# A gated cross-attention block on one core: gates loaded from ScalarE's queue, x placed by TensorE, low parts moved to GpSimd

## The chip, the cores and the metric

The kernel runs on one core of a Trainium2 chip. The metric is the device time of one execution in microseconds (us). The engines are TensorE (PE; PEld are its weight loads), VectorE (DVE), ScalarE (ACT), GpSimd (POOL) and SyncE (SP, which only issues loads and stores here). They run side by side and wait for each other on semaphores.

## The reference

There are 8 batches of 128 tokens with 512 features. Each goes through an attention over a context and then through a feed-forward part with a low-rank routed branch:

```python
def attention(key, value, query):
    sim = einsum('ncs,nds->ncd', key, query) * 128 ** -0.5
    return einsum('ncd,nds->ncs', softmax(sim, axis=1), value)

def ffn(h, gate_w, up_w, down_w, fc1_w, fc2_w, expert_w, gamma, beta):
    top = top_k(h @ gate_w, 2)
    shared = (relu(h @ up_w) ** 2) @ down_w
    routed = (((h @ fc1_w) @ expert_w) * sum(top)) @ fc2_w
    return layernorm(shared + routed) * gamma + beta

x = x + tanh(g_xattn) * attention(ctx, ctx, layernorm(x))
x = x + tanh(g_ffn) * ffn(layernorm(x), ...)
```

`up_w` is 512x1024, `down_w` 1024x512, `fc1_w` 512x256, `expert_w` 256x256, `fc2_w` 256x512 and `gate_w` 512x8. All is float32.

## The kernel before

Every large product is made from split operands: a value is a high part (float32r) and a low part, the difference to the value. `product` adds three matmuls, high by high, high by low and low by high. ScalarE makes a weight's high part (`split_hi`), GpSimd its low part in two chunks (`split_lo`); for fc1 and gate it is VectorE (`gate_parts`, `fc1_lo_part`).

Batches go in pairs, `GROUPS` is 4. Each engine has its own program: a front for the attention of pair 0, then `both(g)` for g = 0 to 2, which mixes the feed-forward of pair g with the attention of pair g + 1, then the feed-forward of pair 3. `both(0)` is written out and also holds what is done once (weights); g = 1 and 2 are a hardware loop. In the names, `n` or `g` is the pair and `b` the batch in it. The order on each engine is the order in the code, and an engine that waits holds up all that is behind in its queue.

The front for a batch: load x and ctx (SP), transpose ctx (`transpose_ctx`, `ctxT_part`), subtract the mean (`make_q`), transpose (`transpose_q`, `qT_part`), scores, the row maximum (`score_max`), the exponential (`exponentials`), division by the sum and multiplication by the tanh of the gate (`normalise_probs`), the product with ctx (`attend`), the addition to x (`add_attended`), statistics (`x1_stats`), GpSimd's power of -0.5 (`inverse_root`), h (`make_h`), its transposes (`transpose_h`) and its split (`hT_hi_part`, `hT_lo_part`). With both batches' h the first up-product (`up(0, 0)`) starts. `expert_fc2(c)` multiplies the two small weights once, into `out_hi` and `out_lo`. `keep_warm` are products whose result nobody reads.

In `both(g)` PE does up 0 to 3 with the next pair's transposes between them, scores, the latent products (`latent`, which also give the gate's 8 columns), and the down-products of batch 0 in four pieces j. Between these stand `attend(n, 0)` and `transpose_latent(g, 1)`. The latter waits for ScalarE's `scaled(g, 1)`, which waits for VectorE's `router_weight(g, 1)`; that one stands behind `make_probs(n, 0)` and `make_probs(n, 1)` in VectorE's queue. `make_probs` has a reciprocal, a scaling (L824), a cast (L832) and a subtraction (L778), all from SBUF but the first. `square_lo_part(g, j)` makes `act_lo` of piece j. GpSimd goes, in the front and in the first group, through the low parts of fc2, up0 to up3, the roots of pair 1, then `v_lo` (ctx of pair 1) and down0 to down3 in turn. The raw weights lie in a ring of six slots, so down0 to down3 are loaded when fc2, up0, up1 and up2 have both parts.

Lines that matter: L310 to L327 (SP's loads), L334 (gates), L385 (transposes), L417 (scores), L427 (`attend` of pair 0), L508 (`transpose_latent`), L615 (every copy of ScalarE), L745 (tanh), L778 (`rest`, VectorE's low parts), L839 (`add_attended`), L906 and L910 (fc1 and gate), L1008 (`split_lo`), L1013 (`inverse_root`).

Of the kernel before, what the change touches and what calls it, by code (L numbers as in the profile page):

```python
# [34 lines left out]
def flamingo_block(nc, x, ctx_in, g_xattn, g_ffn, gate_w, up_w, down_w, fc1_w, fc2_w, expert_w,  # L35
# [33 lines left out]
    with stack:  # L69
# [195 lines left out]
        def attended_bank(n, b):  # L265
            return up_bank[0] if is_first(n) and b else ctx_bank
# [31 lines left out]
        def _(sp):  # L298
# [35 lines left out]
            for g_at, g_in in enumerate((g_xattn, g_ffn)):  # L334
                sp.dma_start(gates[:, g_at:g_at + 1], g_in.rearrange("(a d) -> a d", a=1).to_broadcast([P, 1])
                             ).then_inc(gates_loaded, 16)
# [35 lines left out]
        def _(pe):  # L372
# [47 lines left out]

            def attend(n, b):
                if is_first(n):

                    pe.wait_ge(probs_ready, nth(n, b))
                    if b:
                        pe.wait_ge(ctxT_ready, nth(n, b))
                    pe.matmul(attended_bank(n, b)[:], probs[:, b, :], ctx[:, b, :], start=True, stop=True  # L427
                              ).then_inc(attended, 1)
                    return
# [10 lines left out]
            def transpose_h(n, b):  # L440
                pe.wait_ge(h_ready, nth(n, b))

                if b:
                    pe.wait_ge(x1_ready, nth(n, b))
# [25 lines left out]
            def up(g, j):  # L470
# [5 lines left out]
                elif j == 0:  # L476
                    pe.wait_ge(x1_ready, PAIR)
# [10 lines left out]
            def latent(g, b):  # L488

                if is_first(g) and b == 0:  # L490
# [3 lines left out]
                    pe.wait_ge(gate_lo_ready, 1)  # L494
                else:
# [83 lines left out]
            keep_warm(ident[:], lat_bank, 3)  # L579
            attend(0, 1)  # L580
            expert_fc2(0)
            transpose_h(0, 0)
            expert_fc2(1)
            transpose_h(0, 1)
            keep_warm(ident[:], lat_bank, 4)
# [27 lines left out]
        def _(act):  # L613
# [86 lines left out]

            def scale_affine():
# [39 lines left out]

            ctxT_part(0, 0)
# [3 lines left out]
            ctxT_part(0, 1)  # L746
            expertT_hi_part()
            exponentials(0, 0)
# [5 lines left out]
            out_w_hi_part(0)  # L754
            hT_hi_part(0, 0)
            hT_hi_part(0, 1)
            out_w_hi_part(1)
            split_hi("up3")
            split_hi("fc1")
            both(0)  # L760
# [14 lines left out]
        def _(dve):  # L775
# [59 lines left out]

            def add_attended(n, b):
# [4 lines left out]
            def x1_stats(n, b):  # L841
                wait_apart(dve, x1_ready, nth(n, b))
                layernorm_stats("x1", xs[:, PAIR * n + b, :], n, b)

            def make_h(n, b):
                dve.wait_ge(rstd_ready["x1"], nth(n, b))
                dve.wait_ge(qT_made, nth(n, b))
                dve.tensor_scalar(normed[:, b, :], xs[:, PAIR * n + b, :], moments["x1"][:, b, 0:1],  # L848
# [54 lines left out]
            def fc1_lo_part():  # L903
                dve.wait_ge(hi_ready["fc1"], 1)
                for to, src, hi in lo_chunks("fc1"):
                    dve.tensor_tensor(to, src, hi, ALU.subtract).then_inc(lo_ready["fc1"], 1)  # L906

            def gate_parts():
                dve.wait_ge(gate_loaded, 16)
                dve.tensor_copy(fc1_hi[:, :, LAT:LAT + NE], gate[:]).then_inc(gate_hi_ready, 1)  # L910
                dve.wait_ge(gate_hi_ready, 1)
                rest(fc1_lo[:, :, LAT:LAT + NE], gate[:], fc1_hi[:, :, LAT:LAT + NE], gate_lo_ready)

            def both(g):
# [5 lines left out]
                if is_first(g):  # L920
                    gate_parts()
                    fc1_lo_part()
# [35 lines left out]
            add_attended(0, 1)  # L958
            make_h(0, 0)
            x1_stats(0, 1)  # L960
            hT_lo_part(0, 0)
            make_h(0, 1)
            out_w_lo_part(0)
            hT_lo_part(0, 1)
# [38 lines left out]
        def _(pool):  # L1003
# [17 lines left out]
            def add_beta(n, b):  # L1021

                pool.wait_ge(h_ready, nth(n, b))
                if is_first(n) and b == 0:
                    pool.wait_ge(affine_ready, 2)
# [29 lines left out]
            inverse_root("x1", 0, 0)  # L1055
            pool.wait_ge(h_ready, nth(0, 0))
            split_lo("up0", 0)
            inverse_root("x1", 0, 1)
            pool.wait_ge(h_ready, nth(0, 1))
            split_lo("up0", 1)  # L1060
            for j in range(1, UPS):
# [38 lines left out]
```

## Time and profile before

| | |
|---|---|
| median of 3 runs | 165.72 us (165.62 to 169.14) |
| the profiled execution | 166.94 us |
| its span | 165.1 us |
| mean granted TensorE clock | 0.988 |
| PE busy | 150.6 us, 91% |
| DVE, ACT, POOL busy | 94.4, 67.5, 57.2 us |
| moved by DMA | 12.47 MB |

The span reaches from the first to the last instruction; the time of an execution has some 1.8 us around it. Busy time is that of an engine's own instructions. A granted clock of 1.00 is 2.4 GHz and 0.50 is 1.2 GHz. In the rows, an arrow shows what is written from what is read, then come partitions by elements, and x with a number is how many instructions a row merges; in square brackets stands how long the engine sat idle before it, and what ended that.

### The profile page before, as it was taken

The numbers are of one execution on the slowest core, as the hardware profiler recorded it, in microseconds if no ns is written. First come the engines' busy times: TensorE is split into PE (matmuls) and PEld (weight loads), VectorE is DVE, ScalarE is ACT, GpSimd is POOL, SyncE is SP. The second block draws the span as 40 slices with busy tenths as digits, with TensorE's granted clock in tenths as the row PEclk, the third lists the DMA queues.
The fourth block names the chain that finished last, engine by engine and source line by source line (L and its number), as shares of the span: only waits on it lengthen the run. The fifth ranks groups of instructions, "written<-read, shape, count | busy, mean of one in ns | idle before, by whom it ended". The sixth has DMA issues, their size and how long they took to land.

```text
span 165.1 us, 2896 instructions
## 1 busy us (share of the span) xinstructions
PE 150.6 (91%) x994; PEld 135.8 (82%) x994; DVE 94.4 (57%) x216; ACT 67.5 (41%) x126; POOL 57.2 (35%) x63
## 2 busy tenths in 40 slices
PE   7858889995959999999999999999999999999970
PEld 7744689995738889999878899999888899988970
DVE  1636872699777757623777757326677642231614
ACT  3267377990713112875320207856202045550000
POOL 1206699999541861540014411700036010000101
PEclk9987999999999999999999999999999999999999
DMA  5599995431000001451000011000000110000011
GB/s 169 149 329 361 339 363 176 157 127 67 0 2 0 0 4 64 127 137 57 0 0 2 2 64 64 0 0 0 0 0 0 67 64 0 0 0 4 24 40 64
DMA packets 8986, 12.47 MB, mean 76 GB/s; under 512 B 1424, under 2 KB 4496, under 8 KB 8976
## 3 DMA queue, kind: packets, MB, share of 16 engines
q1 hardware_dynamic: 8976, 12.34, 22.4%
q8 instruction: 6, 0.10, 0.2%
q14 instruction: 4, 0.03, 0.1%
HBM read 10.24 MB, written 2.10 MB: 75 GB/s over the span
## 4 chain that ended last, share of the span: by engine, by line
PE 73%; DVE 11%; ACT 6%; DMA 4%; issue 2%; SPq 2%; DVEq 0%; ACTq 0%
PE down_bank L380 11%; PE down_bank L378 11%; PE down_bank L379 11%; PE up_bank L378 8%; PE up_bank L380 8%; PE up_bank L379 8%; DMA gates<-in_g_ffn_dram 4%; PE down_bank L417 3%; PE ctx_bank L385 2%; DVE act_lo L778 2%; DVE fc_lo L906 2%; PE tok_bank L385 2%; PE lat_bank L378 2%; PE lat_bank L379 2%; PE lat_bank L380 2%
## 5 line engine op out<-in xcount | busy, mean ns | idle before, releaser
L378 PE MATMUL up_bank<-hT_hi,up_hi 128*128 128x256 f32 x128 | 37.0, 289 | 0.5 <-DVE hT_lo L778 0.5
L380 PE MATMUL up_bank<-hT_hi,up_lo 128*128 128x256 f32 x128 | 36.2, 283 | 0.0
L379 PE MATMUL up_bank<-hT_lo,up_hi 128*128 128x256 f32 x128 | 36.2, 283 | 0.0
L378 PE MATMUL down_bank<-down_hi,act_hi 128*128 128x512 f32 (+1 forms) x72 | 27.7, 385 | 0.1
L380 PE MATMUL down_bank<-down_hi,act_lo 128*128 128x512 f32 (+1 forms) x72 | 26.6, 369 | 0.0
L379 PE MATMUL down_bank<-down_lo,act_hi 128*128 128x512 f32 (+1 forms) x72 | 26.5, 367 | 0.0
L778 DVE TENSOR_TENSOR act_lo<-act,act_hi 128x512 fp32r<-128x512 f32 x16 | 12.8, 802 | 23.7 <-ACT act L676 23.7
L378 PEld LDWEIGHTS up_bank<-hT_hi,up_hi 128*128 128x128 f32 x128 | 24.5, 191 | 0.8 <-DVE hT_lo L778 0.7
L1013 POOL TENSOR_TENSOR rstd_x<-rstd_x,neg_half 128x1 f32<-128x1 f32 x16 | 9.3, 587 | 44.3 <-DVE rstd_x L789 39.1
L379 PEld LDWEIGHTS up_bank<-hT_lo,up_hi 128*128 128x128 f32 x128 | 24.5, 191 | 0.1
L380 PEld LDWEIGHTS up_bank<-hT_hi,up_lo 128*128 128x128 f32 x128 | 24.5, 191 | 0.0
L665 ACT ACTIVATE act<-up_bank 128x512 f32<-128x512 f32 x16 | 9.5, 594 | 27.7 <-PE up_bank L380 27.7
L1013 POOL TENSOR_TENSOR rstd_y<-rstd_y,neg_half 128x1 f32<-128x1 f32 x8 | 4.4, 548 | 42.8 <-DVE rstd_y L789 36.3
L380 PEld LDWEIGHTS down_bank<-down_hi,act_lo 128*128 128x128 f32 x72 | 13.5, 188 | 2.3
L378 PEld LDWEIGHTS down_bank<-down_hi,act_hi 128*128 128x128 f32 x72 | 13.6, 188 | 2.0 <-ACT probs L650 0.3
L379 PEld LDWEIGHTS down_bank<-down_lo,act_hi 128*128 128x128 f32 x72 | 13.6, 189 | 1.7
L782 DVE BATCH_NORM_STATS2 stats_x<-xs 128x6 f32<-128x512 f32 (+1 forms) x16 | 11.0, 688 | 3.5 <-DMA xs<-in_x_dram 3.0
L1008 POOL TENSOR_TENSOR down_lo<-raw,down_hi 128x512 fp32r<-128x512 f32 x8 | 11.9, 1506 | 1.7 <-ACT down_hi L615 1.7
L378 PE MATMUL lat_bank<-fc_hi,hT_hi 128*128 128x264 f32 x32 | 9.5, 297 | 2.0 <-issue 2.0
L1008 POOL TENSOR_TENSOR up_lo<-raw,up_hi 128x512 fp32r<-128x512 f32 x8 | 10.7, 1378 | 1.4 <-DVE normed L848 1.4
L417 PE MATMUL down_bank<-ctxT,qT 128*128 128x128 f32 x64 | 9.3, 293 | 2.0 <-ACT ctxT L615 2.0
L1018 POOL TENSOR_TENSOR v_lo<-ctx,v_hi 128x512 fp32r<-128x512 f32 x6 | 7.9, 1312 | 9.0 <-ACT v_hi L615 9.0
(114 smaller groups left out, 293.7 us busy)
## 6 DMA issues: line engine op xcount, KB each, us to landing
xs<-in_x_dram SPq DMA_DIRECT2D x8, 256.0 KB, 3.3
ctx<-in_ctx_dram SPq DMA_DIRECT2D x8, 256.0 KB, 2.8
raw<-in_L_ffn_up_w_dram SPq DMA_DIRECT2D x4, 512.0 KB, 8.9
raw<-in_L_ffn_down_w_dram SPq DMA_DIRECT2D x4, 512.0 KB, 4.0
out_dram<-xs SPq DMA_DIRECT2D x7, 256.0 KB, 2.0
raw<-in_L_ffn_fc_w_dram SPq DMA_DIRECT2D x2, 512.0 KB, 8.4
raw_expert<-in_L_ffn_expert_w_dram SPq DMA_DIRECT2D x1, 256.0 KB, 4.3
gamma<-in_L_ffn_ln_gamma_dram SPq DMA_DIRECT2D x1, 256.0 KB, 5.7
```

The lines of the kernel that those rows point to most:

```text
L378: pe.matmul(to, a_hi, b_hi, start=begins, stop=False)
L379: pe.matmul(to, a_hi, b_lo, start=False, stop=False)
L380: mm = pe.matmul(to, a_lo, b_hi, start=False, stop=ends)
L385: mm = pe.transpose(to[:, k * P:(k + 1) * P], src[:, k * P:(k + 1) * P], ident[:])
L417: mm = pe.matmul(down_bank[b][:, 0:TOK], qT[:, b, k, :], ctxT[:, b, k, :], start=k == 0, stop=k == KH - 1)
L665: act.activation(at, up_bank[j % 2][:], ACT.Relu).then_inc(relu_ready, 1)
L778: dve.tensor_tensor(to, whole, f32(hi), ALU.subtract).then_inc(ready, 1)
L782: dve.bn_stats(stats[k][:, b, :], src).then_inc(stats_ready[k], 1)
L906: dve.tensor_tensor(to, src, hi, ALU.subtract).then_inc(lo_ready["fc1"], 1)
L1008: pool.tensor_tensor(to, src, hi, ALU.subtract).then_inc(lo_ready[k], 1)
L1013: pool.tensor_tensor(rstd[k][:, b, :], rstd[k][:, b, :], neg_half[:], ALU.pow).then_inc(rstd_ready[k], 1)
L1018: pool.tensor_tensor(v_lo[:, b, :], ctx[:, b, :], f32(v_hi[:, b, :]), ALU.subtract).then_inc(v_lo_ready, 1)
```

## The change

Six things change, all of them in the front and in what is done once in the first group:

- SP no longer issues the two gates loads. ScalarE issues them as the first of its queue.
- `attended_bank(0, 1)` is now `lat_bank`. PE first places x of batch 1 there with an ident product (`place_x`, in the place of three `keep_warm`), and `attend(0, 1)` adds to it. VectorE has no `add_attended(0, 1)`; the statistics and h of batch 1 read the bank (`x1_whole`), and ScalarE copies it to `xs` afterwards (`keep_x1`). `latent(0, 0)`, which reuses the bank, waits for that.
- On PE `transpose_h(0, 1)` stands ahead of `expert_fc2(1)`, and the four `keep_warm` after it are gone.
- ScalarE does `exponentials(0, 0)` ahead of `expertT_hi_part`, and `out_w_hi_part(0)` behind the high parts of h. It also makes the gate's high part, at the end of its front.
- VectorE's `gate_parts` and `fc1_lo_part` are gone. GpSimd makes these low parts, behind the roots of pair 1 and ahead of `v_lo_part(1, 0)`. VectorE does both statistics, both h and both low parts of h in turn.
- GpSimd does both roots of pair 0, waits once, for h of batch 0, and then does up0 to up3 without a further wait. `add_beta` waits for `x1_ready`.

```diff
         def attended_bank(n, b):
-            return up_bank[0] if is_first(n) and b else ctx_bank
+            return lat_bank if is_first(n) and b else ctx_bank
...
             load_piece("expert")
-            for g_at, g_in in enumerate((g_xattn, g_ffn)):
-                sp.dma_start(gates[:, g_at:g_at + 1], g_in.rearrange("(a d) -> a d", a=1).to_broadcast([P, 1])
-                             ).then_inc(gates_loaded, 16)
             load_piece("fc2")
...
+            def place_x(b):
+
+                pe.wait_ge(ctxT_ready, nth(0, b))
+                pe.wait_ge(x_loaded[b], 16)
+                pe.matmul(attended_bank(0, b)[:], ident[:], xs[:, b, :], start=True, stop=False)
+
             def attend(n, b):
                 if is_first(n):
 
                     pe.wait_ge(probs_ready, nth(n, b))
-                    if b:
-                        pe.wait_ge(ctxT_ready, nth(n, b))
-                    pe.matmul(attended_bank(n, b)[:], probs[:, b, :], ctx[:, b, :], start=True, stop=True
+                    pe.matmul(attended_bank(n, b)[:], probs[:, b, :], ctx[:, b, :], start=b == 0, stop=True
                               ).then_inc(attended, 1)
...
                     pe.wait_ge(gate_lo_ready, 1)
+                    pe.wait_ge(x1_ready, PAIR)
...
             attend(0, 0)
-            keep_warm(ident[:], lat_bank, 3)
+            place_x(1)
             attend(0, 1)
             expert_fc2(0)
             transpose_h(0, 0)
+            transpose_h(0, 1)
             expert_fc2(1)
-            transpose_h(0, 1)
-            keep_warm(ident[:], lat_bank, 4)
             both(0)
...
+            def keep_x1(b):
+
+                act.wait_ge(h_ready, nth(0, b))
+                act.wait_ge(x1_ready, nth(0, b) - 1)
+                copied(xs[:, b, :], attended_bank(0, b)[:], x1_ready)
...
+            for g_at, g_in in enumerate((g_xattn, g_ffn)):
+                act.dma_start(gates[:, g_at:g_at + 1], g_in.rearrange("(a d) -> a d", a=1).to_broadcast([P, 1])
+                             ).then_inc(gates_loaded, 16)
             ctxT_part(0, 0)
             qT_part(0, 0)
             act.wait_ge(gates_loaded, 32)
             act.activation(gates[:], gates[:], ACT.Tanh).then_inc(tanh_ready, 1)
             ctxT_part(0, 1)
+            exponentials(0, 0)
             expertT_hi_part()
-            exponentials(0, 0)
             split_hi("fc2")
             exponentials(0, 1)
             split_hi("up0")
             split_hi("up1")
             split_hi("up2")
-            out_w_hi_part(0)
             hT_hi_part(0, 0)
             hT_hi_part(0, 1)
+            keep_x1(1)
+            out_w_hi_part(0)
             out_w_hi_part(1)
             split_hi("up3")
             split_hi("fc1")
+            act.wait_ge(gate_loaded, 16)
+            copied(fc1_hi[:, :, LAT:LAT + NE], gate[:], gate_hi_ready)
             both(0)
...
+            def x1_whole(n, b):
+                return attended_bank(n, b)[:] if is_first(n) and b else xs[:, PAIR * n + b, :]
...
-                if is_first(g):
-                    gate_parts()
-                    fc1_lo_part()
                 square_lo_part(g, 2)
...
             x1_stats(0, 0)
-            add_attended(0, 1)
+            x1_stats(0, 1)
             make_h(0, 0)
-            x1_stats(0, 1)
+            make_h(0, 1)
             hT_lo_part(0, 0)
-            make_h(0, 1)
+            hT_lo_part(0, 1)
             out_w_lo_part(0)
-            hT_lo_part(0, 1)
             out_w_lo_part(1)
...
             split_lo("fc2")
             inverse_root("x1", 0, 0)
+            inverse_root("x1", 0, 1)
             pool.wait_ge(h_ready, nth(0, 0))
-            split_lo("up0", 0)
-            inverse_root("x1", 0, 1)
-            pool.wait_ge(h_ready, nth(0, 1))
-            split_lo("up0", 1)
-            for j in range(1, UPS):
+            for j in range(UPS):
                 split_lo(f"up{j}")
             inverse_root("x", 1, 0)
             inverse_root("x", 1, 1)
+            split_lo("fc1")
+            pool.wait_ge(gate_hi_ready, 1)
+            pool.tensor_tensor(fc1_lo[:, :, LAT:LAT + NE], gate[:], f32(fc1_hi[:, :, LAT:LAT + NE]), ALU.subtract
+                               ).then_inc(gate_lo_ready, 1)
             v_lo_part(1, 0)
             split_lo("down0")
```

## Rows read from the trace of the kernel before

**Rows 1.** The page: busy us, share of the span, instructions, of each engine.

```profile
PE 150.6 (91%) x994; PEld 135.8 (82%) x994; DVE 94.4 (57%) x216; ACT 67.5 (41%) x126; POOL 57.2 (35%) x63
```

**Rows 2.** Windows: stretch, length, busy time of each engine, granted clock, DMA share, GB/s.

```profile
10.60:14.30 3.70, 3.61 (x12) 2.60 (x13) 1.59 (x5) 2.92 (x7) 1.80 (x2) 0.54 1.10 360
...
39.00:47.20 8.20, 8.11 (x49) 6.68 (x49) 6.92 (x15) 3.45 (x8) 6.44 (x5) 1.00 0.01 2
...
49.20:160.00 110.80, 110.76 (x735) 101.20 (x735) 60.30 (x143) 39.38 (x77) 25.07 (x29) 1.00 0.08 27
...
164.00:165.10 1.10, 0.00 (x0) 0.00 (x0) 0.00 (x0) 0.00 (x0) 0.00 (x0) 0.71 0.24 79
```

**Rows 3.** Timeline of the front: start us, us, engine, line, what, idle before it.

```profile
5.85 0.60 ACT L615 ACTIVATE qT<-tok_bank 128x512 f32<-128x512 f32 x1 [0.26 <-PE tok_bank L385]
...
6.77 1.06 PE L417 MATMUL down_bank<-ctxT,qT 128*128 128x128 f32 x8
...
8.32 0.68 DVE L808 COPY qT<-up_bank 128x512 f32<-128x512 f32 x1
...
9.86 0.20 ACT L745 ACTIVATE gates<-gates 128x2 f32<-128x2 f32 x1 [3.41 <-DMA gates<-in_g_ffn_dram]
...
10.69 1.89 PE L417 MATMUL down_bank<-ctxT,qT 128*128 128x128 f32 x8 [1.99 <-ACT ctxT L615]
...
15.59 1.13 PE L427 MATMUL up_bank<-ctx,probs 128*128 128x512 f32 x2 [0.58 <-DVE probs L824]
...
17.82 0.69 DVE L782 BATCH_NORM_STATS2 stats_x<-xs 128x6 f32<-128x512 f32 x1
...
19.22 0.56 POOL L1013 TENSOR_TENSOR rstd_x<-rstd_x,neg_half 128x1 f32<-128x1 f32 x1
...
19.89 0.54 DVE L848 TENSOR_SCALAR normed<-xs,moments_x,rstd_x 128x512 f32<-128x512 f32 x1
...
22.55 0.39 PE L378 MATMUL up_bank<-hT_hi,up_hi 128*128 128x256 f32 x1 [0.52 <-DVE hT_lo L778]
```

**Rows 4.** The chain of waits in the front: start us, us, what.

```profile
3.59 6.25 DMA gates<-in_g_ffn_dram
...
9.97 0.59 ACT ctxT L615
```

**Rows 5.** Timeline of the first group, columns as in rows 3.

```profile
32.90 1.27 DVE L910 CAST fc_hi<-gate 128x32 fp32r<-128x32 f32 x1
...
35.36 3.48 DVE L906 TENSOR_TENSOR fc_lo<-raw,fc_hi 128x512 fp32r<-128x512 f32 x2
...
44.63 1.31 DVE L824 TENSOR_SCALAR probs<-probs,exp_inv,gates 128x128 f32<-128x128 f32 x1
45.98 1.22 DVE L832 CAST probs_hi<-probs 128x128 fp32r<-128x128 f32 x1
...
44.58 2.53 POOL L1008 TENSOR_TENSOR down_lo<-raw,down_hi 128x512 fp32r<-128x512 f32 x2 [1.67 <-ACT down_hi L615]
...
38.95 0.36 PE L378 MATMUL lat_bank<-fc_hi,hT_hi 128*128 128x264 f32 x1 [2.00 <-issue]
...
49.24 0.41 PE L508 MATMUL latT_bank<-ident,lat 128*128 128x128 f32 x2 [2.04 <-DVE latT_lo L778]
```

**Rows 6.** By tiles, 22 to 64 us or whole: ns min/median/max, first and last start.

```profile
L778 DVE TENSOR_TENSOR act_lo<-act,act_hi x4: 691/1041/1768, 28.0 to 42.8; 128x512 fp32r<-128x512 f32 x4
...
L824 DVE TENSOR_SCALAR probs<-probs,exp_inv,gates x6: 346/346/1308, 43.6 to 115.5; 128x128 f32<-128x128 f32 x6
...
L832 DVE CAST probs_hi<-probs x2: 228/724/1219, 44.0 to 46.0; 128x128 fp32r<-128x128 f32 x2
...
L1008 POOL TENSOR_TENSOR down_lo<-raw,down_hi x8: 1282/1503/1744, 32.4 to 45.8; 128x512 fp32r<-128x512 f32 x8
...
L335 SPq DMA_DIRECT2D gates<-in_g_xattn_dram x1: 467/467/467, 3.1 to 3.1; - x1
```

**Rows 7.** Windows of SP: stretch, length, granted clock, DMA share, GB/s.

```profile
6.50:8.50 2.00, 1.00 0.05 6
...
9.00:18.00 9.00, 0.81 1.07 362
```

More of the change, by code:

```diff
@@ L443, in transpose_h @@
                 if b:
-                    pe.wait_ge(x1_ready, nth(n, b))
+                    pe.wait_ge(x1_ready, nth(n, 0) if is_first(n) else nth(n, b))
                 else:
@@ L476, in up @@
                 elif j == 0:
-                    pe.wait_ge(x1_ready, PAIR)
+                    pe.wait_ge(ctxT_ready, PAIR)
                 else:
@@ L841, in x1_stats @@
             def x1_stats(n, b):
-                wait_apart(dve, x1_ready, nth(n, b))
-                layernorm_stats("x1", xs[:, PAIR * n + b, :], n, b)
+                if is_first(n) and b:
+                    wait_apart(dve, attended, nth(n, b))
+                else:
+                    wait_apart(dve, x1_ready, nth(n, b))
+                layernorm_stats("x1", x1_whole(n, b), n, b)
             def make_h(n, b):
@@ L847, in make_h @@
                 dve.wait_ge(qT_made, nth(n, b))
-                dve.tensor_scalar(normed[:, b, :], xs[:, PAIR * n + b, :], moments["x1"][:, b, 0:1],
+                dve.tensor_scalar(normed[:, b, :], x1_whole(n, b), moments["x1"][:, b, 0:1],
                                   rstd["x1"][:, b, :], ALU.subtract, ALU.mult).then_inc(h_ready, 1)
@@ L901, in out_w_lo_part @@
                 rest(out_lo[:, c, :], out_w_bank[c][:], out_hi[:, c, :], out_w_lo_ready)
[L903 to L912, printed above, removed]
             def both(g):
@@ L1023, in add_beta @@
                 pool.wait_ge(h_ready, nth(n, b))
+                pool.wait_ge(x1_ready, nth(n, b))
                 if is_first(n) and b == 0:
```

## The prediction

> **What bounds the kernel now.** I read the page first: TensorE (PE) is busy for 91% of the span [rows 1]. So a change pays only where PE waits or runs at the lower clock, and the windows by stage show where that is [rows 2]: from 49.2 to 160.0 us PE is busy for 110.76 of 110.80 us, and nothing in this change touches that stretch. What can be won lies before 49.2, in three places. The first is the front, up to the first up-product at 22.55 [rows 3]. The second and third are two waits of 2.0 us in the first group, at 37 us, before the first latent product, and at 47.2, before `transpose_latent(0, 1)` [rows 5].
>
> The chain of waits names the cause in the front: the second gates load takes 6.25 us from issue to landing, and `ctxT_part(0, 1)`, queued behind the tanh on ScalarE, starts only at 9.97 [rows 4], so that the scores of batch 1 begin at 10.69. PE had then idled for 1.99 us, and from 10.60 to 14.30 its granted clock is 0.54 in the mean, almost all of it the lower level of 1.2 GHz [rows 2]. At that level the scores took 1.89 us against 1.06 for batch 0 [rows 3].
>
> In the timeline of the first group, VectorE (DVE) and GpSimd (POOL) alternate. A cast of only 32 elements takes DVE 1.27 us, the two low chunks of fc1 3.48, and the scaling and the cast of `probs` of batch 1 take 1.31 and 1.22 while POOL works on down3 [rows 5]. By tiles the spread of one and the same instruction is seen: `act_lo` 0.69 to 1.77, the scaling 0.35 to 1.31, the cast 0.23 to 1.22, and POOL's chunk 1.28 to 1.74 [rows 6]. I read it so: a DVE instruction with SBUF sources waits for the POOL instruction that runs, and then holds POOL up for its own time, about 0.44 for 512 elements and little for 128. While POOL is busy, DVE gets one such instruction for each of POOL's.
>
> **The change, part by part.**
>
> *Gates from ScalarE's queue.* An issue costs SP 0.47 us [rows 6], the two about 0.9. On ScalarE they end near 1.7 us, and its first copy feeds on ctx, which no issue there holds up, so they are hidden. If the gates have landed by 6.45, where the `qT` copy ends (5.85 + 0.60), the tanh (0.20) follows at once [rows 3], and `ctxT(0, 1)` ends at 7.6 instead of 10.55. If the landing took 6.25 again, that would be some 0.7 us later and still ahead of PE, which next waits for `qT(0, 1)` on DVE; that ends at 9.00.
>
> *The chain in the front*, with durations from rows 3. Scores of batch 1: 9.05 to 10.1 (1.06, full clock, as PE's idle stretch shrinks from 1.99 to about 0.35). Attend 0: 1.13, to 11.2. `place_x`, a product of the same 128x512 form, takes 1.13 and ends at 12.3; meanwhile DVE adds batch 0 (at most the 0.69 of a 512-element instruction, to 11.9) and makes `probs` of batch 1 (to 12.4). Attend 1: 12.45 to 13.6; it began at 15.59, so 3.1 us earlier. DVE's statistics of batch 0 (0.69 and two small ones) have given a variance at 13.6, those of batch 1, read from the bank, at 14.85. Batch 0's h is done at 15.35 (0.54), batch 1's root (0.56) at 15.45 and its h at 16.05, 2.45 us behind attend; before, h ended at 20.43 and attend at 16.72, 3.7 behind, for an addition and a subtraction stood between. Four transposes, a high and a low part, at 0.6 to 0.7 each, bring the first up-product to 18.15, beside `expert_fc2(1)` with six products at 0.23. It was 22.55: 4.4 us earlier. `keep_x1` (0.60) and the gate copy on ScalarE (32 elements; between the 0.20 of the tanh and 0.60) lie in the time in which ScalarE waits for the first up-product's end, some 3.3 us behind 18.15; without that cover they would delay the first relu by 0.8 to 1.2. The `keep_warm` products that go filled waits.
>
> This step moves the front by the most, yet it doesn't set the end.
>
> *fc1 and gate on POOL.* DVE loses four instructions; the cast and fc1's two took 4.75 us [rows 5]. POOL gains two of 1.28 and one of 32 elements (between nothing and the 0.56 of a [128, 1] power; I take 0.3, as it is nearer to that one), ahead of `v_lo` and all of down. POOL starts up0 at 15.5, when h of batch 0 and both roots are done. Eight chunks of 1.28 and 0.5 of DVE's holds: 26.3. Two roots, the second after DVE's variance of the next group: 27.5. fc1 and gate, with one hold: 30.75. The other ten instructions (two of `v_lo`, eight of down) at 1.28 are 12.8, with some 1.2 of holds: 44.8. Before, POOL's last two chunks began at 44.58 and took 2.53, to 47.1, but it had idled for 1.67 ahead of them, waiting for down3's high part [rows 5]. In that gap DVE did all of `probs` of batch 0. In the new order POOL is 4 us behind ScalarE there, and the gap is gone.
>
> *What it does to PE.* Ups and scores take 14.4 us as before (22.55 to 36.95), now 18.15 to 32.6. fc1 is there at 30.75, so the wait of 2.0 at 37 vanishes. The work from 39.0 to 47.2 took 8.2 [rows 2] and now has one wait in it, 0.9 for down1's low part at 39.4: it ends at 41.7. DVE meanwhile comes out of the second score maximum at 35.7. It then has `act_lo` of piece 3, three instructions of `probs` for batch 0 and three for batch 1. All have SBUF sources and each waits for one POOL instruction, so the last ends where POOL ends, near 44.9. From the end of the cast at 47.20 to PE's transposes at 49.24 it was 2.04 us, with `probs_lo` in it; without that part, some 1.95. So PE goes on at 46.85. It had waited since 41.7: 5.15 us in place of 2.04.
>
> So of the front's 4.4 and the first wait's 2.0 most is given back, and PE resumes 2.4 us earlier than before. An up-product later by up to 1 us would change that little, since POOL's queue sets it.
>
> *The clock.* It fell 1.9 us into an idle stretch in the front, and after PE's end at 160.06 it fell within the last 1.1 us of the span (mean 0.71), some 4.4 us on; it stayed up over the two waits of 2.0 [rows 2]. A wait of 5.15 is longer than all these. Once down, it stayed so for 3.6 us of PE's work (10.69 to 14.3), which costs half, 1.8 us. The bounds are 0 and, if it lasts twice as long, 3.6.
>
> **Sum.** -2.4 + 1.8 = -0.6 us. The profiled execution took 166.94 (span 165.1); that gives 166.3. The median of the three runs is 165.72, so I forecast 165.1. A measurement of this kernel tells about 2%, 3.3 us, from no change.
>
> **The rivals.**
>
> *The clock holds.* Then the 2.4 us stand: 163.3. For it: the two waits that it survived. Against: the last row of rows 2.
>
> *POOL doesn't hold DVE up.* Were `probs` to run at the 0.35 and 0.23 us of its short rows [rows 6], the wait before `transpose_latent(0, 1)` would be gone. The gain is then 4.4 + 4.0 - 0.9 = 7.5 us, 158.2, and with half of it 162. This is what the move to GpSimd is worth if only DVE's load counts. Against it speak all rows of 1.2 us and more for tiny instructions; for a part of it, that the order of the two engines may come out kinder.
>
> *The small loads push x back.* From 6.5 to 8.5 us the DMA engines moved 6 GB/s, where the two gates loads stood behind the first five, and 362 afterwards [rows 7]. If they cost this wherever they stand, they now stand beside the first x and ctx, and everything in the front comes up to 2.1 us later: 165.1 + 2.1 = 167.2, slower than before. It decides once the delay passes 0.6 us. If only their own queue is held, the hole vanishes, and fc2 lands ahead of its high part in my chain. For the delay: the hole. Against: in it the engines were busy for 5% only, so another queue's packets could have passed. The Trainium skill ("DMA: Bandwidth & Descriptors", Issuing engines are not separate DMA queues) says that DMAs from the scalar and sync engines run on the same 16 engines and interleave, and that another issuer saves only the issue time. By that rule the hole would move and not vanish, and the time would be this rival's.
>
> **How the numbers follow.** Forecast, 164.2 to 166.2: 0.42. Clock holds: 0.20, a quarter of it beyond 2%. POOL kinder, 158 to 162.4: 0.17. Loads in the way, 166 to 167.6: 0.14. The rest, 0.07, is a cost unseen (ScalarE waiting for fc2 or gate_w ahead of work that PE needs), slower by over 2%. Faster by over 2%: 0.17 + 0.05 = 0.22; slower: 0.07; within: 0.71. The range, 162.0 to 167.6, leaves out most of the third case and the rest, no more than 2 in 10.
>
> **What would show it.** The first up-product at 18.2, or 20.3 if x is late. No wait before the first latent. The six `probs` instructions of group 1 at 1.2 to 1.3 us each; POOL without a gap until about 44.8; PE idle for some 5 us before `latT_bank`, then a granted clock near 0.5 for some 3.6 us. I am wrong if that wait is under 3 us, if `probs` runs at 0.35, or if DMA moves nothing between 2 and 4 us.

## The result, and the profile after

The changed kernel takes 169.31 us in the median of 4 runs (168.71 to 169.33), the kernel before beside it 165.67 (165.57 to 169.14): a ratio of 1.0186, with a 95% interval of 1.014 to 1.0233. It is slower by 1.9%, and outside the range of 162.0 to 167.6. The profiled execution took 168.71 us, with a span of 166.9. Executions of one and the same kernel differ by up to 2.8%, the slower ones mostly at a lower mean granted clock, so each experiment below is read by its median and by its trace.

The page of the changed kernel: busy us, share and instructions of each engine [rows 1], then two of its DMA queues with packets, MB and share.

```profile
PE 151.5 (91%) x982; PEld 136.3 (82%) x982; DVE 92.9 (56%) x211; ACT 68.2 (41%) x128; POOL 59.7 (36%) x66
...
q1 hardware_dynamic: 8688, 12.34, 22.4%
...
q10 hardware_dynamic: 288, 0.00, 0.1%
```

Its windows, with the columns of [rows 2].

```profile
2.00:6.00 4.00, 2.84 (x14) 2.54 (x12) 1.06 (x3) 0.95 (x1) 0.00 (x0) 1.00 0.47 123
...
8.70:11.70 3.00, 3.00 (x16) 3.00 (x15) 1.04 (x4) 0.77 (x2) 0.55 (x1) 0.50 1.08 365
...
49.52:53.50 3.98, 3.98 (x12) 3.28 (x13) 1.81 (x5) 1.60 (x3) 0.55 (x1) 0.60 0.00 0
54.00:161.50 107.50, 107.50 (x721) 98.55 (x720) 58.02 (x138) 37.80 (x74) 24.54 (x28) 1.00 0.08 28
```

And one window of the kernel before, for the first of these.

```profile
2.00:6.00 4.00, 3.61 (x22) 3.13 (x20) 1.83 (x5) 0.77 (x3) 0.56 (x1) 1.00 0.92 307
```

The front of the changed kernel in the timeline [rows 3].

```profile
1.18 0.46 ACTq L750 DMA_DIRECT2D gates<-in_g_ffn_dram  x1
...
6.57 0.63 PE L382 MATMUL ctx_bank<-ident,ctx 128*128 128x128 f32 x4 [1.72 <-DMA ctx<-in_ctx_dram]
...
8.99 1.92 PE L414 MATMUL down_bank<-ctxT,qT 128*128 128x128 f32 x8
...
12.54 1.16 PE L414 MATMUL down_bank<-ctxT,qT 128*128 128x128 f32 x8 [0.28 <-DVE qT L821]
...
15.86 1.13 PE L428 MATMUL lat_bank<-ctx,probs 128*128 128x512 f32 x2 [0.44 <-DVE probs L837]
...
22.22 0.38 PE L375 MATMUL up_bank<-hT_hi,up_hi 128*128 128x256 f32 x1
```

The tanh no longer holds `ctxT_part(0, 1)` up, and PE's wait of 1.99 us is gone. In its place PE waits for ctx of batch 0. From 2 to 6 us, when x and ctx come in, the DMA engines move 123 GB/s instead of 307. The hole of 6.5 to 8.5 [rows 7] has moved ahead of the data that everything waits for. The clock falls here too, from 8.7 to 11.7. The first up-product starts at 22.22; it was 22.55.

The first group [rows 5], from DVE, PE and POOL.

```profile
40.39 1.13 DVE L837 TENSOR_SCALAR probs<-probs,exp_inv,gates 128x128 f32<-128x128 f32 x1
41.56 1.20 DVE L845 CAST probs_hi<-probs 128x128 fp32r<-128x128 f32 x1
42.79 1.27 DVE L791 TENSOR_TENSOR probs_lo<-probs,probs_hi 128x128 fp32r<-128x128 f32 x1
...
46.55 1.25 DVE L791 TENSOR_TENSOR probs_lo<-probs,probs_hi 128x128 fp32r<-128x128 f32 x1
47.72 0.16 DVE L887 MAX8 top<-lat_bank 128x8 f32<-128x8 f32 x1
...
42.82 0.47 PE L375 MATMUL down_bank<-down_hi,act_hi 128*128 128x512 f32 x1 [0.77 <-POOL down_lo L1012]
49.52 0.66 PE L510 MATMUL latT_bank<-ident,lat 128*128 128x128 f32 x2 [4.37 <-DVE latT_lo L791]
...
39.70 7.95 POOL L1012 TENSOR_TENSOR down_lo<-raw,down_hi 128x512 fp32r<-128x512 f32 x6
```

POOL has no gap from 19.22 to 47.65, all six `probs` instructions take 1.1 to 1.3 us, and these 7.2 us stand ahead of `router_weight(0, 1)`. The wait before the first latent product is gone, the one before `transpose_latent(0, 1)` has grown from 2.04 to 4.37, and the clock falls behind it. PE resumes 0.28 us later than before (49.52 against 49.24), and the fall then costs 3.98 x 0.40 = 1.6 us. Together 1.9, they account for the 1.8 by which the spans differ.

### The profile page after: what moved, and what is told of

It reads as the page before. It is cut to its first block, busy times and chain, and to the rows that moved or that the text cites. A ratio compares the mean times of both kernels' runs of the same rounds, so it can differ in the third digit from the quotient of the medians.

```text
span 166.9 us, 2879 instructions
## 1 busy us (share of the span) xinstructions
PE 151.5 (91%) x982; PEld 136.3 (82%) x982; DVE 92.9 (56%) x211; ACT 68.2 (41%) x128; POOL 59.7 (36%) x66
## 4 chain that ended last, share of the span: by engine, by line
PE 82%; DVE 8%; DMA 4%; issue 2%; POOL 1%; SPq 1%; ACT 0%; DVEq 0%; ACTq 0%; POOLq 0%
PE down_bank L375 11%; PE down_bank L377 11%; PE down_bank L376 11%; PE up_bank L375 9%; PE up_bank L377 9%; PE up_bank L376 9%; PE down_bank L414 5%; DMA ctx<-in_ctx_dram 4%; PE ctx_bank L382 3%; PE tok_bank L382 2%; PE lat_bank L375 2%; PE lat_bank L377 2%; PE lat_bank L376 2%; DVE probs_hi L845 1%; DVE probs L837 1%
## 5 line engine op out<-in xcount | busy, mean ns | idle before, releaser
L375 PE MATMUL down_bank<-down_hi,act_hi 128*128 128x512 f32 (+1 forms) x72 | 28.2, 392 | 0.8 <-POOL down_lo L1012 0.8
L376 PE MATMUL down_bank<-down_lo,act_hi 128*128 128x512 f32 (+1 forms) x72 | 27.0, 374 | 0.0
L795 DVE BATCH_NORM_STATS2 stats_x<-xs 128x6 f32 (+1 forms) x15 | 10.3, 689 | 5.5 <-DMA xs<-in_x_dram 5.0
L1012 POOL TENSOR_TENSOR down_lo<-raw,down_hi 128x512 fp32r<-128x512 f32 x8 | 10.9, 1395 | 0.0
L616 ACT ACTIVATE hT_hi<-tok_bank 128x512 fp32r<-128x512 f32 x4 | 2.4, 598 | 20.6 <-PE tok_bank L382 20.6
L1032 POOL TENSOR_TENSOR xs<-xs,beta 128x512 f32<-128x512 f32 (+1 forms) x8 | 10.4, 1311 | 0.0
```

Of the source, the lines that this page charges most:

```text
L375: pe.matmul(to, a_hi, b_hi, start=begins, stop=False)
L376: pe.matmul(to, a_hi, b_lo, start=False, stop=False)
L795: dve.bn_stats(stats[k][:, b, :], src).then_inc(stats_ready[k], 1)
L1012: pool.tensor_tensor(to, src, hi, ALU.subtract).then_inc(lo_ready[k], 1)
L1032: pool.tensor_tensor(at, at, beta[:], ALU.add).then_inc(x1_beta_ready, 1)
```

## The experiments

Spans are those of the profiled runs; "before" and "after" are the two kernels. The table has all runs, in the order in which they are told. They were made on several chips, where before itself had medians of 165.67 to 167.42, so rows are compared by their ratios and only roughly by their medians. The columns are the median, the ratio to before on the same chip with its interval, and from the trace the start of the first up-product, PE's wait before `transpose_latent(0, 1)`, and the next group's first up-product, behind which each profiled run takes another 103.0 to 103.2.

| | us | ratio | first up | wait | next up |
|---|---|---|---|---|---|
| before | 165.67 | | 22.55 | 2.04 | 62.04 |
| after | 169.31 | 1.0186 [1.014, 1.0233] | 22.22 | 4.37 | 63.78 |
| e2_gates_only | 167.78 | 1.0123 [1.0054, 1.0192] | 21.76 | 1.45 | 61.75 |
| e8_fc1_pool_only | 169.25 | 1.0168 [1.0059, 1.0277] | 21.53 | 3.47 | 63.95 |
| e1_gates_sp | 169.41 | none | 21.35 | 4.41 | 63.06 |
| e3_fc1_dve | 167.45 | 1.0061 [1.0018, 1.0103] | 21.50 | 2.51 | 61.87 |
| e4_warm | 167.61 | 1.0076 [1.0036, 1.0117] | 21.50 | filled | 62.38 |
| e6_tanh_only | 166.38 | 0.9963 [0.9918, 1.0008] | 21.69 | 2.04 | 61.17 |
| e5_tanh_late | 166.72 | 1.0034 [0.9992, 1.0077] | 19.54 | 4.38 | 61.14 |
| e7_early | 166.87 | 1.0051 [1.0014, 1.0087] | 19.74 | 3.47 | 61.78 |
| e12_gates_row | 165.82 | 0.9954 [0.9906, 1.0001] | 19.32 | 4.41 | 61.05 |
| e10_route_only | 164.60 | 0.9855 [0.9749, 0.9962] | 22.02 | 0.66 | 59.92 |
| e9_route_first | 162.38 | 0.9728 [0.9643, 0.9813] | 19.66 | 0.70 | 57.32 |
| e13_row_route | 161.76 | 0.9739 [0.9674, 0.9804] | 18.72 | 0.64 | 56.60 |
| e15_before_route | 164.59 | 0.9883 [0.9838, 0.9928] | | | |

### Each half of the change alone

e2_gates_only is before with the gates loads moved, e8_fc1_pool_only is before with the low parts of fc1 and gate moved to POOL (ScalarE makes the gate's high part, as in after).

```diff
 e2
-                sp.dma_start(gates[:, g_at:g_at + 1], ...)    # behind load_piece("expert")
+                act.dma_start(gates[:, g_at:g_at + 1], ...)   # first of ScalarE's queue
 e8
-                if is_first(g):
-                    gate_parts()
-                    fc1_lo_part()
...
+            split_lo("fc1")                                   # POOL, ahead of v_lo_part(1, 0)
+            pool.tensor_tensor(fc1_lo[:, :, LAT:LAT + NE], gate[:], ...)
```

> The kernel before with one part of the change alone: the gates loads from ScalarE's queue. Theory A: x and ctx land 1.2 to 2.3 us later as in the changed kernel, and the earlier tanh only gives that back, so the first up-product comes at 23 to 24 us (22.55 before) and the time is 166.3 to 167.5, slower than before (165.7). Rival B: the loads cost nothing by themselves, ctxT of batch 1 comes 2 us earlier and the time is 163 to 165.

> The kernel before with one part of the change alone: GpSimd makes the low parts of fc1 and gate (ScalarE the gate's high part). Theory C: the wait of 2.0 us before the first latent product goes, but the idle gap of GpSimd before down3 goes too, all six probs instructions take 1.1 to 1.3 us, the wait before the latent transposes grows from 2.0 to 4 or 5 and ends about 1 us later than 49.24, and the clock falls in it: 167 to 168.5. Rival D (VectorE's load counts): both waits shrink, 162 to 164.

With the gates loads alone PE's wait for ctx is there (1.76 us, transposes at 6.60), and the kernel is slower by 1.2%. But the first up-product came at 21.76, not at 23 to 24 as I had expected, and the span, 164.8, is 0.3 shorter than that of before: this profiled run was the shortest of its four. So the 1.2% stands on the medians alone, and the trace doesn't show where it is lost: the clock takes 1.7 us behind the first latent product (4.86 x 0.35), but the front and the shorter wait of 1.45 give that back.

With POOL's new work alone nearly the whole loss is there, more than I had expected (169.25 for 167 to 168.5). Its window behind the wait:

```profile
48.78:54.00 5.22, 5.22 (x14) 4.21 (x15) 2.49 (x7) 1.60 (x3) 0.55 (x1) 0.52 0.00 0
```

PE resumes at 48.78, 0.46 us earlier than before, but in this run the clock didn't fall in the front, and the first up-product came 1.02 earlier. Counted from there, PE resumes 0.56 later than in before (27.25 for 26.69 us), and 5.22 x 0.48 = 2.5 us go to the clock: together 3.1, where the next group starts 2.9 later by the same count (42.42 for 39.49). So the POOL move loses mostly by the clock. In the place of two waits of 2.0 us, which the clock outlived, stand 0.47, 0.90 and 3.47.

### Each half undone

e1_gates_sp is after with the gates loads on SP again, e3_fc1_dve is after with the two low parts on DVE in their old place.

```diff
 e1
-                act.dma_start(gates[:, g_at:g_at + 1], ...)
+                sp.dma_start(gates[:, g_at:g_at + 1], ...)    # behind load_piece("expert")
 e3
-            split_lo("fc1")                                   # and the gate's, on POOL
+                if is_first(g):
+                    gate_lo_part()
+                    fc1_lo_part()                             # DVE, ahead of square_lo_part(g, 2)
```

> The changed kernel with one part undone: the two gates loads are issued by SP again, behind the expert weights; all else stays. Theory A (the 256 four-byte pieces at the head of the transfers hold up x and ctx): the first transposes of ctx start near 4.3 us instead of 6.57, the scores of batch 0 run at full clock, but tanh again waits for the gates until about 9.9, so that the first up-product comes near 21.0 instead of 22.2; the time falls from 169.3 to about 168.3. Rival B (the new order or the ident product made the front late, not the loads): transposes early, but the first up-product stays at 22 or later and the time at 169.3.

> The changed kernel with the low parts of fc1 and gate on VectorE again, in the first group where they stood. Theory C (they lengthen GpSimd's queue, whose instructions VectorE's probs then wait for): GpSimd has an idle gap before down3 again, the second probs are short in part, the wait before the latent transposes falls from 4.4 to about 2 us and the clock doesn't fall there; a wait of some 2 us before the first latent product returns; sum about -2 us, 167.3. Rival D (VectorE's load is what counts): the wait stays at 4.4 or grows, and the time is 171 or more.

The loads alone, back on SP, bring x and ctx early again (transposes at 4.64 us) but also the old stall, since the tanh still stands ahead of `ctxT_part(0, 1)`:

```profile
10.59 1.13 PE L417 MATMUL down_bank<-ctxT,qT 128*128 128x128 f32 x8 [1.75 <-ACT ctxT L619]
```

Its four runs lie at 166.81, 167.97, 170.85 and 171.49, so its time tells little; in the trace the first up-product comes 0.87 earlier than in after and the next group's 0.72.

With fc1 back on DVE the wait shrinks to 2.51 us and the ratio falls from 1.0186 to 1.0061. Two things that I had expected didn't come: no wait stands before the first latent product, and the clock fell all the same. Its window behind the wait:

```profile
47.60:51.60 4.00, 3.94 (x12) 3.22 (x13) 1.89 (x6) 1.60 (x3) 0.55 (x1) 0.62 0.00 0
```

### The clock by itself

e4_warm is after, with PE's wait filled by products whose result nobody reads.

```diff
                 attend(n, 0)
+                if is_first(g):
+                    keep_warm(ident[:], tok_bank, 24)
                 transpose_latent(g, 1)
```

> The changed kernel with 24 idle products of 128 columns put before transpose_latent of batch 1 in the first group, inside the wait. Theory C: the clock holds there at 1.00, the wait's end doesn't move, and what was lost at the lower clock (some 1.6 to 1.9 us) comes back: 167.5. If the lower clock in this stretch costs nothing because another engine sets the pace: 169.3.

Windows of e4_warm, the wait and what follows it, and two rows of its timeline.

```profile
44.00:50.00 6.00, 6.00 (x53) 5.93 (x52) 4.88 (x8) 0.75 (x2) 2.96 (x3) 1.00 0.00 0
50.00:54.00 4.00, 4.00 (x19) 3.27 (x19) 2.52 (x7) 1.61 (x3) 0.55 (x1) 1.00 0.00 0
```

```profile
44.26 5.52 PE L388 MATMUL tok_bank<-ident 128*128 128x128 f32 x48
49.62 0.38 PE L510 MATMUL latT_bank<-ident,lat 128*128 128x128 f32 x2
```

The transposes start at 49.62, near the 49.52 of after, but the clock holds. From the transposes to the next group it is 12.76 us for 14.26 in after: the fall costs 1.5. The median is 1.7 lower. The filling was too long: it held PE to the end, while DVE, whose `MAX8` started at 47.03 for 47.72 in after, had finished `latT_lo` at 48.68. So the edit cost some 0.8 us itself (an estimate, from the 1.80 us between `MAX8` and the transposes in after).

### The stall in the front

e6_tanh_only is before with the tanh moved back; e5_tanh_late is e1 with the same edit. The lines are those of e5; in e6 the last two calls ahead of the tanh stand in the order of before.

```diff
             qT_part(0, 0)
-            act.wait_ge(gates_loaded, 32)
-            act.activation(gates[:], gates[:], ACT.Tanh).then_inc(tanh_ready, 1)
             ctxT_part(0, 1)
             exponentials(0, 0)
             expertT_hi_part()
+            act.wait_ge(gates_loaded, 32)
+            act.activation(gates[:], gates[:], ACT.Tanh).then_inc(tanh_ready, 1)
```

> The changed kernel with the gates loads on SP's queue where they were, and the tanh (with its wait) moved behind the exponential and the expert weights' copy on ScalarE, so that the late gates hold up nothing. Theory A (the place of the loads is what cost the front): x and ctx land as in the kernel before, the scores of batch 1 start near 9.1 us, and the first up-product comes at 18 to 19.5 us instead of 22.2. Theory C (GpSimd's queue): the wait before the latent transposes stays at 4 to 5 us; the sum is some 3 us less than the changed kernel, 165 to 166. Rival B (the new order costs the front): the first up-product stays at 21 or later and the time near 169.

> The kernel before with one edit: the tanh stands behind the first exponential, so that ctxT of batch 1 doesn't wait for the gates. Theory A: scores of batch 1 at 9.1 instead of 10.7 and at full clock, the first up-product 2 to 3 us earlier than 22.55; of that, what GpSimd's queue leaves, 1 to 2.5 us, shows in the time: 163.5 to 165. Rival (the front's gain is given back in full in the first group): 165.7.

In before the edit frees the scores of batch 1 (9.53 instead of 10.69), yet the first up-product moves only to 21.69, and the time, 166.38 where I had expected 163.5 to 165, can't be told from before. With `place_x` and the new order (e5) it comes at 19.54. So the chain of the changed front is indeed shorter by 2 us, provided that the data is there. At `transpose_latent(0, 1)` e5 still waits 4.38 us, and the kernel only draws level with before (166.72; I had expected 165 to 166).

e7_early is e5 with the two low parts off POOL and on DVE, at the very start of the first group.

```diff
             def both(g):
                 n = g + 1
+                if is_first(g):
+                    fc1_lo_part()
+                    gate_lo_part()
```

> As e5_tanh_late, and the low parts of fc1 and gate on VectorE, at the start of the first group, where it idles for 1.9 us. Theory C: GpSimd is done with down3 near 42 instead of 47.7 us, the wait before the latent transposes begins earlier and shrinks to 2 to 3.5 us, no wait before the first latent product: 161 to 163.5. If VectorE's load there delays the next work instead: 165 or more.

POOL's last six chunks, in e5 and in e7:

```profile
37.03 7.96 POOL L1012 TENSOR_TENSOR down_lo<-raw,down_hi 128x512 fp32r<-128x512 f32 x6
```

```profile
36.81 7.97 POOL L1024 TENSOR_TENSOR down_lo<-raw,down_hi 128x512 fp32r<-128x512 f32 x6
```

I had expected POOL to be done near 42 and 161 to 163.5 us. POOL's end, 44.99 in e5, moved only to 44.78: what POOL was spared it idled away ahead of the second root of pair 1, 2.11 us, waiting for DVE. The wait on PE is 3.47 with 0.92 ahead of `attend(1, 0)`, five of the six `probs` still take 1.1 to 1.3 us ahead of `router_weight`, and nothing is gained over e5. So this run doesn't tell what a shorter queue of POOL would bring.

### What makes the loads dear: the queue or the pieces

e12_gates_row is after, from the same queue, with two one-element loads that a product by a row of ones spreads. `place_x`, which uses the same bank, waits for the tanh.

```diff
-                act.dma_start(gates[:, g_at:g_at + 1], g_in.rearrange("(a d) -> a d", a=1).to_broadcast([P, 1])
+                act.dma_start(gates_row[:, g_at:g_at + 1], g_in.rearrange("(a d) -> a d", a=1)
...
+            pe.matmul(lat_bank[:, 0:2], ones_row[:], gates_row[:], start=True, stop=True).then_inc(gates_spread, 1)
...
-            act.activation(gates[:], gates[:], ACT.Tanh).then_inc(tanh_ready, 1)
+            act.activation(gates[:], lat_bank[:, 0:2], ACT.Tanh).then_inc(tanh_ready, 1)
```

> The changed kernel, but each gate is loaded from ScalarE's queue as one element into a row of one partition, and TensorE spreads the row to 128 partitions with a product by a row of ones (one small product, its result in the latent's bank, where tanh reads it). The same queue at the same time, two pieces instead of 256. Theory (the 256 pieces of four bytes held the transfers back, not the queue they came from): the transfers of 2 to 6 us run near the rate of before (about 300 GB/s instead of 98 to 148), context(0,0) lands near 3 us, the context transposes start near 4.4 instead of 6.6, and the first up-product starts at 18.5 to 20 instead of 22.2. The wait ahead of the first transposed latent stays 4.4 to 5 us with the clock's fall in it, so the time is 165.5 to 167.5, 2 to 3.5 under the changed kernel. Rival (issuing two more transfers at the head of ScalarE's queue is itself what delays x and context): context transposes stay later than 6 us, the first up-product stays later than 21.5, and the time stays at 168.5 to 169.5.

The queue of the page, a window and three rows of the timeline, of e12_gates_row.

```profile
q10 hardware_dynamic: 4, 0.00, 0.0%
```

```profile
2.00:6.00 4.00, 4.00 (x21) 4.00 (x20) 1.43 (x4) 1.08 (x2) 0.56 (x1) 1.00 0.99 315
```

```profile
4.64 1.06 PE L386 MATMUL ctx_bank<-ident,ctx 128*128 128x128 f32 x4
...
19.32 0.39 PE L379 MATMUL up_bank<-hT_hi,up_hi 128*128 128x256 f32 x1
...
46.63 0.41 PE L515 MATMUL latT_bank<-ident,lat 128*128 128x128 f32 x2 [4.41 <-DVE latT_lo L799]
```

The rival, that ScalarE's queue itself delays x, falls: with 4 packets in place of 288 the stretch runs at 315 GB/s, ctx is there at 4.64, the first up-product starts 2.9 us earlier and the ratio goes from 1.0186 to 0.9954. The landing of the gates isn't what changed the front, for in after the tanh followed the `qT` copy without a wait, at 8.20. Whether the number of the pieces or their size counts, no run tells. The wait of 4.41 is untouched, as expected.

### What makes the wait long: DVE's order

In the first group `router_weight(g, 1)` moves ahead of `make_probs(n, 1)`. e10_route_only is after with this edit, e9_route_first is e7 with it, e13_row_route is e12 with it, e15_before_route is before with it.

```diff
+                if is_first(g):
+                    router_weight(g, 1)
+                    latT_lo_part(g, 0)
+                    make_probs(n, 1)
+                else:
+                    make_probs(n, 1)
+                    router_weight(g, 1)
+                    latT_lo_part(g, 0)
-                make_probs(n, 1)
-                router_weight(g, 1)
-                latT_lo_part(g, 0)
```

> The changed kernel, but in the first group of samples VectorE does the router weights of sample 1 and the low part of the transposed latent ahead of the attention probabilities (1,1), not behind them. Theory (VectorE's queue order, six probability instructions slowed by GpSimd's low parts, is what keeps the transposed latent late): the wait ahead of the first transposed latent of 4.4 us falls under 1.5, a wait of about 1 us comes in ahead of the second attend product, the clock is granted at 0.9 or more from 44 to 54 us, and the time is 165.5 to 167, some 2.5 to 3.5 under the changed kernel. Rival (the lost time is GpSimd's own chain, the down low parts that end at 47.65, and reordering VectorE only moves the same wait): a wait of 3 us or more with a fall of the clock stands somewhere from 44 to 54, and the time stays above 168.3.

Rows of e10_route_only's timeline.

```profile
43.80 0.16 DVE L887 MAX8 top<-lat_bank 128x8 f32<-128x8 f32 x1
...
45.59 0.41 PE L510 MATMUL latT_bank<-ident,lat 128*128 128x128 f32 x2 [0.66 <-DVE latT_lo L791]
48.66 0.47 PE L375 MATMUL ctx_bank<-v_hi,probs_hi 128*128 128x512 f32 x1 [1.26 <-DVE xs L855]
...
39.50 8.00 POOL L1017 TENSOR_TENSOR down_lo<-raw,down_hi 128x512 fp32r<-128x512 f32 x6
```

Its windows there.

```profile
40.00:47.00 7.00, 5.57 (x32) 4.38 (x30) 5.92 (x11) 2.61 (x6) 7.00 (x6) 1.00 0.11 37
47.00:54.00 7.00, 5.74 (x28) 4.47 (x27) 5.79 (x13) 0.64 (x2) 2.61 (x4) 1.00 0.00 0
```

`MAX8` starts at 43.80 instead of 47.72. POOL's chain ends within 0.2 us of where it did and holds PE up for 0.77 us only, as in after; the rival that it is the bound falls. The clock stays at 1.00 from 40 to 65. The ratio goes from 1.0186 to 0.9855, and the span is 3.8 us shorter; the median of 164.60 is below the 165.5 to 167 that I had expected.

> The kernel of e7_early (gate loads on the SP queue behind the expert weights, tanh behind the first exponentials, the low parts of fc1 and of the gate on VectorE at the start of the first group) with the router weights of sample 1 and the low part of the transposed latent ahead of the probabilities (1,1) in the first group. Theory (both causes taken away, the placed x keeps its gain in the front): first up-product at 19.7, the wait ahead of the first transposed latent under 1.5 us, no fall of the clock from 44 to 54 us, next group's first up-product at 59.3 to 60.3, time 163 to 164.8: faster than before by 1 to 2%. Rival (the waits move to the attend and down products behind it and the clock falls all the same): next group's first up-product at 61 or later and time 166 to 167.5, as e7_early.

> The changed kernel with both causes mended and no part of it taken back: gates as two one-element loads from ScalarE's queue spread by TensorE (as in e12_gates_row), and in the first group the router weights of sample 1 and the low part of the transposed latent ahead of the probabilities (1,1) (as in e10_route_only). fc1's and the gate's low parts stay on GpSimd. Theory (the two causes add, and GpSimd taking fc1 costs nothing once the route is first): first up-product at 19.3, the 37.9 us from there to the next group's first up-product that e10_route_only showed (22.02 to 59.92), so that product at 57.2, and a time of 162 to 163, as e9_route_first with fc1 on VectorE (57.32 and 162.38). Rival (with fc1's low parts on GpSimd its chain of down low parts becomes the bound once the front is early): a wait of 1.5 us or more for down_lo on TensorE near 40 to 45, next group's product at 58.5 or later, time 163.5 to 165.5.

Rows of e13_row_route's timeline, and its windows.

```profile
39.31 0.47 PE L379 MATMUL down_bank<-down_hi,act_hi 128*128 128x512 f32 x1 [0.79 <-POOL down_lo L1025]
42.27 0.41 PE L515 MATMUL latT_bank<-ident,lat 128*128 128x128 f32 x2 [0.64 <-DVE latT_lo L799]
45.34 0.47 PE L379 MATMUL ctx_bank<-v_hi,probs_hi 128*128 128x512 f32 x1 [1.26 <-DVE xs L863]
```

```profile
2.00:44.00 42.00, 38.58 (x255) 32.85 (x253) 27.91 (x59) 29.77 (x54) 33.24 (x29) 1.00 0.65 219
44.00:54.00 10.00, 8.74 (x43) 7.22 (x43) 8.24 (x19) 1.53 (x3) 5.61 (x7) 1.00 0.00 0
```

Both kernels beat before by 2.6 to 2.7%, at 162.38 and 161.76 us, a little more than I had expected of either (from 163 and from 162). The two causes add: of after's span of 166.9, the pieces are worth 2.8 (e12), the order 3.8 (e10), 6.6 in sum, and both together 7.2 (e13). fc1 on POOL costs next to nothing any more. From first up to next up it is 37.88 us with it (e13), 37.66 without (e9), and e13's wait for `down_lo` is 0.79, where the rival wanted 1.5 or more.

> The kernel before, with only the order of VectorE in the first group changed: router weights of sample 1 and the low part of the transposed latent ahead of the probabilities (1,1). Theory (the parts of the change in the front are worth about 2.5 us of their own, first up-product 19.3 to 19.7 instead of 22.55 once the gates no longer hold x back): first up-product stays near 22, the wait ahead of the latent's product stays near 2, the one ahead of the transposed latent goes from 2.04 to under 0.7, next group's first up-product at 60.2 to 61, time 164 to 165.3. Rival (the order of VectorE is the whole gain and the front's saving is swallowed later): next group's product at 57.3 to 58.5, time 162 to 163.3, as e9_route_first.

The order alone gives before 1.2%, 164.59 us. Its profiled run, with 166.91, was the longest of its eleven, so only the median is read, and the table has no times of its trace. The change with both causes mended is 2.8 us faster than that, and the rival that DVE's order is the whole gain falls.

## Why the prediction was wrong

**Gates from ScalarE's queue: the step that failed.** It priced two issues on the queue, 0.9 us and hidden, and nothing for x and ctx. The issues themselves were hidden (0.41 and 0.46 us). But the 256 pieces of four bytes now stood beside the first x and ctx, whose transposes began at 6.57 where the kernel before began them at 4.36, and e12 shows that it was the pieces. My argument against this, that in the hole of [rows 7] the DMA engines were busy for 5% only and another queue's packets could pass, failed: they were busy for 0.47 here, and the other queue's data came at 123 GB/s. The Trainium skill ("DMA: Bandwidth & Descriptors", Issuing engines are not separate DMA queues) says that loads run on the same 16 engines and interleave, whichever engine issued them. The trace agrees: the hole moved and didn't vanish.

**The chain in the front.** Sized 0.6 to 1.2 too short where the data is there: 18.15 was forecast, and e13 shows 18.72 and e12 19.32. In after the first up-product came at 22.22, 4.07 late. Of these, 1.2 is the chain (e12), 2.2 the late x (21.50 in e3 and e4, which have the front of after and kept the clock in it), and 0.7 the fall of the clock. The scores of batch 0 began 2.2 later than before (8.99 against 6.77), those of batch 1 3.5 behind my 9.05; between them lies the stretch at half the clock, in which batch 0's scores took 1.92 us for 1.06. A fall of the clock at that place was in no part of my sum, for I took PE's idle stretch as shrunk; it stood ahead of the transposes instead.

**fc1 and gate on POOL.** This held. POOL's gap vanished, the six `probs` took 1.1 to 1.3 us, and the first latent's wait vanished. POOL's chain ended at 47.65 for 44.8: it began up0 at 19.22 for 15.5 and was 0.9 shorter than forecast. The two waits on PE of 5.15 and 0.9 were 4.37 and 0.77. PE resumed at 49.52 instead of 46.85, and the 2.7 between are the late front: in e12, where x is early, it resumed at 46.63. One small term was off: from the last `probs_lo` to PE's transposes it is 1.72 us in both kernels, where I took 1.95, since `probs_lo` was 0.29 of the 2.04.

**The clock.** It fell behind the wait, as forecast. The term was 1.8; the windows show 1.6, and e4 against after 1.5.

**The sum.** With the true front it reads +0.3 + 1.6, not -2.4 + 1.8. Of the 4.2 us between the forecast of 165.1 and the measured 169.31, 2.4 lie in the profiled run (168.71 for 166.3) and are the late front. The other 1.8 come from the last step: I took 1.2 off, since the profiled run of before lay that far above its median, and after's lay 0.6 below. e12 says the same: profiled it took 165.94, by my sum 166.3, but its median is 165.82 and not 165.1. Why it doesn't carry over stays open. Before has runs in which the clock hardly falls (in the last two rounds eight of 28 with means of 0.996 to 1.00, at 165.4 to 166.7 us), and after had none, 0.975 to 0.986; but three of after's four had 0.986 and took longer than the profiled one with 0.975.

The rival in which the small loads push x back is what happened; I gave it 0.14. It too came out low, at 167.2, by that same last step. The rival on the scale of the profile, 166.3 + 2.1 = 168.4, is near the 168.71 of the profiled run. Of the 3.6 between the medians, 1.8 is between the profiled runs, 1.3 is before's profile above its median, and 0.6 is after's below its own.

**The other rivals.** The clock holding, and POOL not holding DVE up, are both ruled out by the rows above.

## What to carry to other kernels

A load's price is its pieces and what stands beside it, not its bytes: move a 512-byte broadcast of four-byte pieces and ask which transfer it now shares the engines with, or load one element and spread it on chip. When an engine is relieved at a place where another holds it up, ask what is queued behind the held instructions: a short one that a critical engine waits for belongs ahead of them, and that was worth more than all of the relief. When a change joins two short waits of TensorE into a long one, price the clock as well, and don't take the profiled run's distance to its median off the new kernel too.

## What was not expected of the hardware

Two loads of 128 four-byte pieces, 1 KB in all, cut the rate of 2 to 6 us from 307 to 123 GB/s, with the engines' busy share at 0.47: half of their time neither the pieces nor the large loads filled it. In that window 243 of the small packets took 2.9% of the engines' time, the large loads 44.3%. With one-element loads (e12) the rate was 315, and from 6 to 9 us, where before has its hole, 357.

The length of a wait alone doesn't tell whether the clock falls. Before kept 1.00 over the 2.00 us ahead of the first latent product [rows 2, 5]; e2_gates_only, with 1.99 at the same place, did not:

```profile
38.14:43.00 4.86, 4.86 (x24) 4.57 (x25) 3.48 (x9) 2.67 (x8) 3.96 (x3) 0.65 0.02 8
```

In after the clock was lost at 8.7 us, 2.1 us after PE had waited for 1.72. e10 and e13 kept it over the 1.26 us at 48.66 and 45.34.

VectorE's instructions on 128 elements take 0.2 to 0.35 us alone [rows 6] and 1.1 to 1.3 beside POOL. In e13 the same three took 1.12, 1.19 and 1.27 for batch 0; the last of batch 1, which began when POOL had ended, took 0.29. The Trainium skill ("SBUF — State Buffer", Who interferes with whom) says that the issue order decides which of the two blocks the other; here it was nearly always VectorE that stood behind: POOL's last six chunks took 1.33 us each in after, against 1.28 for the shortest [rows 6].
